# Two-layer graph transformer on eight cores: biases in a constant feature, key projection folded, requests re-ordered, leaky scores on ScalarE

### Which function is being tuned?

```python
# x: 2048x128 f32, adj: 2048x2048 int32
def attend(n):                                  # layer 0, n = layernorm(x)
    q, k, v = n @ Wq.T + bq, n @ Wk.T + bk, n @ Wv.T + bv
    s = where(adj > 0, q @ k.T / sqrt(128), -9e15)
    return elu(softmax(s, -1) @ v)
def gat(n):                                     # layer 1
    Wh = n @ W
    e = Wh @ a[:128] + (Wh @ a[128:]).T
    e = where(e > 0, e, 0.2 * e)                # leaky score
    return elu(softmax(where(adj > 0, e, -9e15), 1) @ Wh)
x = x + attend(layernorm(x))
x = x + moe(layernorm(x))                       # 8 experts of 128, best 2, GELU, itself adds its input
x = x + gat(layernorm(x))
x = x + moe2(layernorm(x))                      # 8 experts of 256, best 2, ReLU
```

### Which lines change?

Layer norm's rows have mean zero, so the last feature is minus the sum of the others. The last feature is now a constant 1: the projection weights are transposed, the last column is subtracted from the others, and the bias takes its place. Wq and Wk so folded are multiplied into one matrix, and scores are `(n A) n.T`: `tT` replaces q, the normalized `xT` itself replaces k. ScalarE centres groups 0 to 2 and GpSimd group 3, where VectorE did all. The low halves of t and v come from PSUM on VectorE; t of groups 1 to 3 and v are made among the first row tiles. GpSimd's mask half is now the second. The adjacency is requested behind x, the weights between adjacency tiles 5 to 11, and w1b and w2b have a semaphore each. The expert weights are split in group 2 of attention, and `w_a` is made in the expert stage. In layer 1 ScalarE's Prelu writes the leaky scores of the two own tiles, in place of two copies on ScalarE and two operations on VectorE.

```diff
...
+RSTD_STEPS = (0, 1, 2, 4)
+def first_centre_act(act, g):
+    act.wait_ge(first_shift, g + 1)
     if g >= 2:
-        dve.wait_ge(post.turned, g - 1)
+        act.wait_ge(post.turned, g - 1)
     for n in tiles_in(g):
-        dve.tensor_scalar(first_xn[g % 2][:, n % GROUP, :], x[:, n, :], first["mv"][:, n, 0:1],
-                          first["rstd"][:, n:n + 1], ALU.subtract, ALU.mult).then_inc(post.centred, 1)
+        act.activation(first_xn[g % 2][:, n % GROUP, 0:ONE], x[:, n, 0:ONE], ACT.Identity,
+                       bias=first["shift"][:, n:n + 1], scale=first["rstd"][:, n:n + 1])\
+           .then_inc(post.centred, 1)
+def first_centre_gp(gp, g):
+    gp.wait_ge(post.turned, g - 1)
+    for n in tiles_in(g):
+        gp.tensor_scalar(first_xn[g % 2][:, n % GROUP, 0:ONE], x[:, n, 0:ONE], first["neg"][:, n:n + 1],
+                         first["rstd"][:, n:n + 1], ALU.add, ALU.mult).then_inc(last_centred, 1)
 def first_turn_pe(pe, g):
-    pe.wait_ge(post.centred, GROUP * (g + 1))
+    if g < LAST_GROUP:
+        pe.wait_ge(post.centred, GROUP * (g + 1))
+    else:
+        pe.wait_ge(last_centred, GROUP)
     if g >= 2:
...
+    pe.transpose(bank[V_BANK][:, D:2 * D], folded[:, 2, :], ident[:, :]).then_inc(w_joined, 1)
+def t_pe(pe, g):
     pe.wait_ge(post.lo_done, g + 1)
-    banks = QKV_BANKS[g % 2]
...
+    if g == 0:
+        pe.wait_ge(split_lo, 1)
+    else:
+        pe.wait_ge(t_lo, g)
+    for n, (s, t) in enumerate(SPLIT3):
+        mm = pe.matmul(bank[T_BANK][:, :], qk_v[:, s, 0:D], xT[:, g, t, :], start=n == 0, stop=n == 2)
+    mm.then_inc(t_ready, 1)
+def t_act(act, g):
+    act.wait_ge(t_ready, g + 1)
+    act.activation(tT[:, 0, g * GW:(g + 1) * GW], bank[T_BANK][:, :], ACT.Copy, scale=QSCALE / WSCALE)\
+       .then_inc(t_hi, 1)
+def t_dve(dve, g):
+    mine = slice(g * GW, (g + 1) * GW)
+    dve.wait_ge(t_hi, g + 1)
+    dve.scalar_tensor_tensor(tT[:, 1, mine], bank[T_BANK][:, :], QSCALE / WSCALE, tT[:, 0, mine],
+                             ALU.mult, ALU.subtract).then_inc(t_lo, 1)
+def v_pe(pe, g):
+    pe.wait_ge(post.lo_done, g + 1)
+    if g > 0:
+        pe.wait_ge(v_lo, g)
     for u in range(GROUP):
         for n, (s, t) in enumerate(SPLIT3):
-            mm = pe.matmul(bank[banks[2]][:, u * P:(u + 1) * P], xT[:, g, s, u * P:(u + 1) * P],
-                           wq[:, t, 2, :], start=n == 0, stop=n == 2)
+            mm = pe.matmul(bank[V_BANK][:, u * P:(u + 1) * P], xT[:, g, s, u * P:(u + 1) * P],
+                           qk_v[:, t, D:2 * D], start=n == 0, stop=n == 2)
     mm.then_inc(v_ready, 1)
-def qkv_act(act, g):
...
+def v_act(act, g):
+    act.wait_ge(v_ready, g + 1)
+    act.activation(v16[:, GROUP * g:GROUP * (g + 1), 0, :], tiles_of(V_BANK), ACT.Copy, scale=1.0 / WSCALE)\
+       .then_inc(v_hi, 1)
 def v_dve(dve, g):
-    dve.wait_ge(v_ready, g + 1)
...
     mine = slice(GROUP * g, GROUP * (g + 1))
-    act.wait_ge(v_done, g + 1)
...
+    dve.wait_ge(v_hi, g + 1)
+    dve.scalar_tensor_tensor(v16[:, mine, 1, :], tiles_of(V_BANK), 1.0 / WSCALE, v16[:, mine, 0, :],
+                             ALU.mult, ALU.subtract).then_inc(v_lo, 1)
...
-GP_COLS, DVE_COLS = slice(0, N // 2), slice(N // 2, N)
+DVE_COLS, GP_COLS = slice(0, N // 2), slice(N // 2, N)
...
 def chunk_pe(pe, A, n, c):
     for k, (s, t) in enumerate(SPLIT3):
-        mm = pe.matmul(bank[c][:, :], qT[s][:, bass.ts(n, P)], kT[t][:, c * GW:(c + 1) * GW],
+        mm = pe.matmul(bank[c][:, :], tT[:, s, bass.ts(n, P)], xT[:, c, t, :],
                        start=k == 0, stop=k == 2)
     mm.then_inc(A.s["scores_ready"], 1)
 def scores_pe(pe, A, g, u):
     n = GROUP * g + u
-    held(pe, (q_lo, g + 1))
+    held(pe, (t_lo, g + 1))
     for c in range(CHUNKS):
         held(pe, (A.s["masked"], CHUNKS * (n - 1) + c + 1))
         chunk_pe(pe, A, n, c)
-def masked_max0(dve, A, g, u):
+def masked_max0(dve, A, g, u, norm_before={}):
     n, w = GROUP * g + u, u % 2
-    held(dve, (A.s["mask_made"], n + 1), (A.s["mask_made_gp"], n + 1), (A.s["turned"], QUARTERS * (n - 1)),
+    held(dve, (A.s["mask_made"], n + 1), (A.s["turned"], QUARTERS * (n - 1)),
          (A.s["exp_done"], n - 1), (A.s["max_negated"], n - 1))
     for c in range(CHUNKS):
-        held(dve, (A.s["scores_ready"], CHUNKS * n + c + 1))
+        if c in norm_before:
+            first_lo_dve(dve, norm_before[c])
+        held(dve, (A.s["scores_ready"], CHUNKS * n + c + 1),
+             (A.s["mask_made_gp"], n + 1 if c >= CHUNKS // 2 else 0))
...
     pe.matmul(bank[6][:, 0:2], wT, acol[:, :], start=True, stop=True).then_inc(w_a_ready, 1)
...
-    held(pe, (post.lo_done, GROUPS + g + 1))
+    held(pe, (post.lo_done, GROUPS + g + 1), (a_done, 1))
     for n, (s, t) in enumerate(SPLIT3):
         mm = pe.matmul(bank[6][:, :], wa_rep[:, s, :], xT[:, g, t, :], start=n == 0, stop=n == 2)
     mm.then_inc(b_ready, 1)
 def b_act(act, g):
-    held(act, (b_ready, g + 1))
-    act.activation(bcast_b02[:, bass.ts(g, GW)], bank[6][:, :], ACT.Copy, scale=SLOPE / WSCALE)\
-       .then_inc(b_done, 1)
-    act.activation(bcast_b[:, bass.ts(g, GW)], bank[6][:, :], ACT.Copy, scale=1.0 / WSCALE)\
-       .then_inc(b_done, 1)
+    held(act, (b_ready, g + 1), (a_done, 1))
+    for u in range(OWN):
+        act.activation(z[:, u, bass.ts(g, GW)], bank[6][:, :], ACT.Prelu, bias=own_a[:, u:u + 1],
+                       scale=1.0 / WSCALE, alpha=SLOPE).then_inc(b_done, 1)
 def wh_pe(pe, g):
-    held(pe, (a_done, 1), (b_done, 2 * (g + 1)))
+    held(pe, (b_done, OWN * (g + 1)))
...
+    for c in range(CHUNKS):
+        if c == 1:
+            v_pe(pe, 0)
+            first_turn_pe(pe, 3)
+        pe.wait_ge(t_lo, 1)
+        pe.wait_ge(post.lo_done, c + 1)
         chunk_pe(pe, A, 0, c)
-    w_a_pe(pe)
+    v_pe(pe, 1)
     for g in range(GROUPS):
         last = g == GROUPS - 1
         for u in range(GROUP):
...
                 scores_pe(pe, A, g + (u + 1) // GROUP, (u + 1) % GROUP)
             old_pair, old_w, old_there = before(g, u, 2)
             pair, w, there = before(g, u, 1)
-            if g == 0 and u == PAIR:
-                pe.wait_ge(v_lo, GROUPS)
+            if g == 0 and u == 0:
+                v_pe(pe, 2)
...
                     values_pe(pe, A, pair, w, QUARTERS * (u % 2) + q, PAIR * QUARTERS)
                 if last and u == GROUP - 1 and q == 1:
                     norm_turn(pe, pre, i, FIRST_BANK, (A.s["masked"], CHUNKS * TILES))
+            if g == 0 and u == 0:
+                v_pe(pe, 3)
...
 def attention_dve(dve):
...
-    dve.wait_ge(rest_loaded, 160)
-    dve.tensor_tensor(gbias[:, :], gbias[:, :], gbias2[:, :], ALU.add).then_inc(bias_made, 1)
-    dve.wait_ge(bias_made, 2)
+    masked_max0(dve, A, 0, 0, {2: 2, 3: 3})
+    mask_dve(dve, A, 0, 1)
+    v_dve(dve, 1)
...
         for u in range(GROUP):
             pair, w, there = before(g, u, 2)
             if not (last and u + 1 >= GROUP):
                 masked_max0(dve, A, g + (u + 1) // GROUP, (u + 1) % GROUP)
+            if g == 0 and u == 0:
+                v_dve(dve, 2)
             spill(dve, "dve", A, g, u, (0, 1))
             if there and u % 2 == 1:
                 elu_dve(dve, A, pair, w)
...
             spill(dve, "dve", A, g, u, (2, 3))
             if g == 0 and u == 0:
+                v_dve(dve, 3)
+            if g == 0 and u < GROUPS - 1:
+                t_dve(dve, u + 1)
+            if g == 2 and u == 0:
+                b2_split_dve(dve)
                 split_dve(dve, early_splits[1:LOADED], 1)
-            if g == 0 and u == 1:
-                b2_split_dve(dve)
-                split_dve(dve, early_splits[LOADED:], LOADED)
+                dve.tensor_tensor(gbias[:, :], gbias[:, :], gbias2[:, :], ALU.add).then_inc(bias_made, 1)
+                dve.wait_ge(bias_made, 1)
             if last and u == 1:
...
     A, i = at[0], 0
     exp_act(act, A, 0, 0)
-    b2_split_act(act)
-    act.wait_ge(w1a_loaded, 80)
-    split_act(act, early_splits[1:LOADED])
-    act.wait_ge(w_a_rep, 1)
-    split_act(act, early_splits[LOADED:])
+    v_act(act, 1)
+    v_act(act, 2)
     for g in range(GROUPS):
         last = g == GROUPS - 1
...
             if there and u % 2 == 0:
                 elu_act(act, A, pair, w)
+            if g == 0 and u == 0:
+                v_act(act, 3)
+            if g == 0 and u < GROUPS - 1:
+                t_act(act, u + 1)
+            if g == 2 and u == 0:
+                b2_split_act(act)
+                act.wait_ge(w1a_loaded, 80)
+                split_act(act, early_splits[1:LOADED])
             if last and u == 0:
-                act.wait_ge(late_w_loaded, 32)
+                act.wait_ge(w1b_loaded, 16)
                 act.activation(w1b[:, 0, :], w1b_raw[:, :], ACT.Copy, scale=WSCALE).then_inc(w1b_hi, 1)
...
     cols = slice(j * GW, (j + 1) * GW)
-    held(dve, (b_done, 2 * (j + 1)), (a_done, 1))
     for u in range(OWN):
```

(173 more changed lines are left out.)

143 lines of the change are left out of this document (44 added, 99 removed).

### What does the profiler show before the change?

One profiled execution on the slowest core, in us unless ns is written; L12 is line 12 of the kernel. 1 busy time (PEld: TensorE's weight loads), 2 busy tenths in 40 slices (PEclk: granted clock), 3 DMA queues, 4 the chain that ended last, 5 costly groups with the idle time before them and its releaser, 6 DMA issues.

```text
span 297.7 us, 4666 instructions; the slowest of 8 cores (284.0 to 297.7 us)
## 1 busy us (share of the span) xinstructions
PE 239.1 (80%) x1538; PEld 160.5 (54%) x1538; DVE 208.2 (70%) x615; ACT 156.6 (53%) x268; POOL 113.4 (38%) x123
## 2 busy tenths in 40 slices
PE   0267964999999999993879957899999987486696
PEld 0134532677777777772668823344544533476495
DVE  1678889889999999991864556678467459366524
ACT  1058972466757676764565464343634544561242
POOL 5327799535446454431050143165092040400200
PEclk9999997799999999999697999999999999799699
DMA  5877231443333434293000000000000000000000
GB/s 131 246 212 226 92 94 48 141 143 141 144 141 144 150 138 163 117 283 143 0 2 0 2 1 0 0 2 0 0 1 2 1 0 2 0 0 1 2 0 20
DMA packets 7223, 21.84 MB, mean 73 GB/s; under 512 B 1792, under 2 KB 4640, under 8 KB 4896
## 3 DMA queue, kind: packets, MB, share of 16 engines
q1 hardware_dynamic: 6624, 21.28, 21.7%
q10 hardware_dynamic: 576, 0.26, 0.7%
HBM read 21.41 MB, written 0.13 MB: 72 GB/s over the span
## 4 chain that ended last, share of the span: by engine, by line
issue 33%; PE 30%; DVE 12%; POOL 11%; DMA 9%; ACT 3%; ACTq 1%; SPq 0%; POOLq 0%; DVEq 0%
PE bank L426 9%; PE bank L509 7%; PE bank L469 6%; DMA bvb<-in_bv 5%; DMA w2b<-in_w2b 5%; PE bank L1316 3%; PE bank L1297 2%; POOL post_xn L208 2%; DVE pT L482 2%; POOL pre_xn L208 2%; POOL pre_rstd L195 2%; DVE z L446 2%; DVE mask_own L401 1%; POOL post_rstd L195 1%; POOL gm_e L656 1%
## 5 line engine op out<-in xcount | busy, mean ns | idle before, releaser
L401 POOL TENSOR_SCALAR mask_slot<-slotA 128x1024 bf16<-128x1024 int32 x14 | 52.3, 3734 | 42.1 <-DMA slotA<-in_adj 38.2
L487 ACT ACTIVATE pT<-bank 128x512 f16<-128x512 f32 x64 | 37.9, 596 | 42.8 <-PE bank L469 42.5
L482 DVE TENSOR_TENSOR pT<-bank,pT 128x512 f16<-128x512 f32 x64 | 42.8, 686 | 19.9 <-ACT pT L487 19.1
L509 PE MATMUL bank<-pT,v 128*128 128x256 f16 x384 | 53.4, 279 | 0.0
L469 PE MATMUL bank<-ident,z 128*128 128x128 f32 x256 | 40.7, 287 | 15.3 <-DVE pT L482 12.8
L426 PE MATMUL bank<-slotB 128*128 128x512 f16 x192 | 46.7, 394 | 0.0
L469 PEld LDWEIGHTS bank<-ident,z 128*128 128x128 f32 x256 | 31.7, 148 | 21.0 <-issue 14.2
L509 PEld LDWEIGHTS bank<-pT,v 128*128 128x128 f16 x384 | 38.5, 100 | 4.7
L778 PE MATMUL bank<-hid_ring,w2a 128*128 128x512 f32 x64 | 33.5, 605 | 4.8 <-DVE hid_ring L767 4.6
L446 DVE CUSTOM_DVE_ANT_0 z<-bank,mask_slot 128x512 f32<-128x512 f32 x56 | 35.5, 684 | 1.3 <-PE bank L426 0.7
L753 ACT ACTIVATE hid_ring<-bank,b1a 128x512 f32<-128x512 f32 x32 | 21.9, 687 | 23.4 <-PE bank L746 22.7
(11 more groups left out here) (181 smaller groups left out, 373.5 us busy)
## 6 DMA issues: line engine op xcount, KB each, us to landing
slotA<-in_adj SPq DMA_DIRECT2D x16, 1024.0 KB, 5.5
x<-in_x SPq DMA_DIRECT2D x4, 256.0 KB, 9.1
w1b_raw<-in_w1b SPq DMA_DIRECT2D x1, 1024.0 KB, 10.8
w2b<-in_w2b SPq DMA_DIRECT2D x1, 1024.0 KB, 13.4
raw<-in_w1a SPq DMA_DIRECT2D x1, 512.0 KB, 9.3
w2a<-in_w2a SPq DMA_DIRECT2D x1, 512.0 KB
raw<-in_wqkv ACTq DMA_DIRECT2D x1, 192.0 KB, 4.0
out<-x SPq DMA_DIRECT2D x1, 128.0 KB, 1.8
```

The source lines that it names most:

```text
L401: return eng.tensor_scalar(mask_of(n)[:, cols], adj_slot[:, n % 2, cols], 0.0, MASKED, ALU.is_le, ALU.mult)
L482: eng.tensor_tensor(pT16[:, u // 2, keys, 1, rows], src, pT16[:, u // 2, keys, 0, rows], ALU.subtract).then_inc(A.s[f"spilled{q % 2}"], 1)
L487: eng.activation(pT16[:, u // 2, keys, 0, rows], src, ACT.Copy).then_inc(A.s["spilled_hi"], 1)
L509: mm = pe.matmul(bank[6 + w][:, 0:PAIR * P], v16[:, j, s, :], pT16[:, w, j, t, :], start=j == 0 and n == 0, stop=j == TILES - 1 and n == 2)
```

### What were the times without the change?

| what | value |
|---|---|
| time, median of 3 runs | 297.31 us (297.14 to 298.05) |
| the profiled execution: its own time | 299.48 us |
| its span, slowest of 8 cores (284.0 to 297.7) | 297.7 us |
| busy: TensorE matmul, weight load | 239.1 us (80%), 160.5 us (54%) |
| busy: VectorE, ScalarE, GpSimd | 208.2 us (70%), 156.6 us (53%), 113.4 us (38%) |
| chain that ended last: issue, PE, DVE, POOL, DMA | 33%, 30%, 12%, 11%, 9% |

### What was expected?

The kernel was taken as bound first by a chain of arrivals, then by TensorE. Terms: 12 + 1.5 + 6 - 3.5 + 1.5 = 17.5 us less, so 279.8 us, range 272.5 to 288.5.

### Faster or slower?

Run time stayed within half a per cent, up by 0.42%.

Over 20 runs of each, the changed kernel takes 299.68 us (median) against 298.41 us. The ratio is 1.0042, with a 95% interval of 1.0022 to 1.0063: about 1.3 us slower. Some 17 us less was forecast. One run of the 20 on either side, and three of the six of the run with w1b and w2b apart, show four of the cores at a lower clock and take some 20 us longer; the ratios leave such runs out. The profiled execution took 300.83 us, its slowest core's span is 298.8 us (all cores 293.7 to 298.8), and VectorE is busy 195.1 us where it was 208.2.

The account below looks back on a forecast made before the run.

Parts of the forecast that it names:

- The front: Start of the kernel: biases as single rows and one projected matrix start row 0's scores near 19 to 20; gains 12 us.
- Late v and t work: Early attention rows: takes about as much VectorE time again as the 3.35 us of weight splits that leave this stretch.
- The 1.5 us of clock: Fourth row's twelve slow score matmuls (4.65 us against 2.59) mostly recover because TensorE is kept busier: 1.5 us gained.
- The splits inside attention: Attention, TensorE full and VectorE nearly so: the splits' 3.35 us and ScalarE's share mostly show, minus 3.5 us.
- The 3.35 us of the forecast: VectorE's time for the weight splits between 42.38 and 45.73 before the change, expected to mostly show inside attention.
- The wait for w2b: End of attention: ScalarE no longer waits 4.4 us and TensorE should not restart at lower clock; together 6 us.
- The leaky scores: Tail: last block's leaky scores leave VectorE (1.42 us), ScalarE's second copy becomes the second row's score; 1.5 us gained.
- The way to a slower end that was named: Prelu's two table loads per block and requests behind x delaying row 0's mask: about 300 us; slower overall given 0.04.

### Why was the prediction wrong?

The kernel came out about 1.3 us slower; 279.8 us and 17.5 us less were forecast. Row n below is the nth of attention's sixteen row tiles, counted from 0, and its time is the start of VectorE's maximum of it, as the median of the cores.

The main cause: the rebuilt front and the work moved into attention cost 9 us, where 10 us were to come from them (12 and 1.5 for the front, less 3.5 for the splits). The kernel before with only the other two parts, w1b and w2b counted apart and leaky scores by Prelu, runs at 0.974 of the time before, the whole change at 1.004. Those two parts took off 7.7 us together, and the rest took it back. Against that run the changed kernel is 2.3 us ahead at row 0 and then loses 5.2 us in rows 0 to 4, where the v and t work was put, and 6.6 us in rows 9 to 14, behind the splits of the expert weights.

**The front, 12 us forecast, none at row 0: the step that failed.** It was forecast that row 0's scores would start near 19 to 20 us and that all behind them would come as much sooner. They started at 21.7 in place of 28.9 (medians of the cores; the 30.5 from which the 12 us were reckoned is the slowest core's), so 7 us sooner, yet row 0's maximum came at 32.5 us, as late as the 32.8 before. From start to maximum row 0 took 3.9 us before, when every group was already projected, and 10.8 after. The start of a row was priced, its end was not. Between the first and the last chunk of row 0, TensorE's order holds a group of v and a turn, and VectorE's order puts the low halves of groups 2 and 3 behind the maxima of the chunks ahead; each is a round trip through three engines, and the granted clock on the slowest core was 0.77 from 24 to 32 us. With that order alone changed, row 0's maximum came at 26.5 us and the kernel ran at 0.986 of the time before in place of 1.004, some 5.3 us less. So the earlier arrivals were real, and the order spent them: with it mended, half of the 12 us is there.

**Rows 0 to 4, 5.6 us lost where a gain was forecast.** Late v and t work was said to weigh about what the splits had weighed there. By VectorE's busy time that is so (24.6 us in these rows, 25.7 before), but its low half of t waits for ScalarE's high half, which stands behind a 2 us exponential, and the next row's maximum waits behind that. With t's low half put behind the next maximum, these rows took 2.6 us less, though the kernel's time did not move beyond its interval. The other 3 us were not traced by a run. The likely cause is a cost that the forecast left out, TensorE's own: its matmuls for v and t raise its busy time in these rows from 22.1 to 28.0 us. The 1.5 us of clock didn't come either: TensorE's clock in these rows is 0.90, and 0.88 before.

**The splits inside attention, minus 3.5 us forecast, minus 5.6 in rows 9 to 11.** The direction was right, and the term was priced as work only. VectorE also waits 2.5 us for ScalarE at the first split, TensorE runs dry for 4.6 us and restarts at half its clock. With VectorE's share moved behind the next row's maximum, the low clock was gone on five of eight cores, these rows took 3.0 us less and the kernel about 2 us less. The 2.6 us that remain are by their size the work itself, below what was forecast. The 3.35 us of the forecast were read beside busy GpSimd: the split of a 128x128 weight took 1.25 us there and 0.29 inside attention.

**The wait for w2b, 6 us forecast, about 3 measured alone.** The mechanism is right: row 14 to 15 takes 9.5 us in place of 14.1. The term was priced from the wait of 4.4 us on the slowest core; by the median of the cores it was 2.8. With w1b and w2b counted apart alone, the ratio was 0.9895 (0.9778 to 1.0011), so the size is uncertain.

**The leaky scores, 1.5 us forecast, 4.8 measured alone (ratio 0.9838).** Some 3 us of it lie behind row 15 and are this part's; the rest is a shorter wait for w2b in that execution. Only the tail was priced. In the last expert group the same VectorE operations had stood ahead of the experts' weighting and made TensorE wait 2.0 us; with Prelu 0.8. That these two terms together were forecast at 7.5 us and measured at 7.7 is luck: the one was half of its forecast, the other more than double. Table loads for Prelu did not appear: five loads of 1283 ns before and after.

**The way to a slower end that was named** gave table loads for Prelu and a late mask as its reasons. Neither came: GpSimd had made its halves of the masks of rows 0 and 1 by 26.3 us, ahead of the maximum of row 0's third chunk at 29.1 us. The kernel did end slower, but by the orders of work on the engines.

One thing softened the result: the metric is the slowest core. At the last norm the median core is 3.6 us later than before, but the time only 1.3 us. Before, the wait for w2b, none on one core and 4.4 us on another, helped to draw the cores apart (row 15 between 139.0 and 150.4 us, spans 284.0 to 297.7); after, they are together (152.2 to 155.0, spans 293.7 to 298.8).

### What carries over to other kernels?

Price a rebuilt start at the moment when the first full unit of work is done, not when its first matmul can start: write down each engine's order, and count every place where an engine's next instruction waits for another engine's low-priority one. Work that is moved into a full loop costs its duration on every engine that takes part in it, TensorE too, and also the wait of its place in the order; a pair of halves made on two engines should stand in both orders where the first is surely done. Several changes in one need their parts run alone: here two were worth 7.7 us and the third cost 9.

### What did the runs show of the hardware?

A tiny operation on VectorE can take a microsecond beside GpSimd: adding 128x8 gate biases took 0.16 us in the kernel after and 1.00 us in the run with the weight splits a row later, where GpSimd had just begun a mask. The timelines, first of the kernel after (core 7), then of that run (core 5):

```profile
111.87 0.16 DVE L999 TENSOR_TENSOR gbias<-gbias 128x8 f32<-128x8 f32 x1
```

```profile
111.10 4.05 POOL L427 TENSOR_SCALAR mask_slot<-slotA 128x1024 bf16<-128x1024 int32 x1 [2.46 <-DMA slotA<-in_adj]
111.57 1.00 DVE L986 TENSOR_TENSOR gbias<-gbias 128x8 f32<-128x8 f32 x1
```

The eight cores of that run bear it out. On the five where the mask had begun 0.06 to 0.47 us earlier, the addition took 1.00 us; on the three where it had begun 0.02 us earlier or not yet, 0.16. The mask itself went on for 2.6 us behind the addition, so VectorE did not wait for its end. Why the two meet is not shown by these runs.

The other point is the broadcast of a bias. As 64 KB to 128 partitions it landed 13.80 us after its request, which was made at 2.30 us, beside those of x and just ahead of the first adjacency tiles. As a single row of 0.5 KB, with the adjacency requested only from 6.6 us on, it landed after 4.86 us. Size and company changed together, and no run here parts them.
